# Adding the causal mask to the maxima with one full-height product a bank instead of four half-height ones

## Chip, cores and metric

The kernel runs on one core of a Trainium2 chip. The metric is device time in microseconds (us) of one execution. Engines are named as in the profile: PE is TensorE (PEld its weight loads), DVE is VectorE, ACT is ScalarE, POOL is GpSimd, SP issues transfers.

## What is computed

One transformer layer with adaptive layer norm: 8 sequences of 512 tokens, width 256, attention with 16 heads of 16, then a switch layer that sends each token to one of 8 experts. Only causal attention matters for this change:

```python
Q, K = _rope(Q, pos), _rope(K, pos)
scores = jnp.einsum('bhqd,bhkd->bhqk', Q, K) * scale
causal = jnp.tril(jnp.ones((S, S), dtype=bool))
scores = jnp.where(causal, scores, NEG_INF)
weights = jax.nn.softmax(scores, axis=-1)
attn = jnp.einsum('bhqk,bhkd->bhqd', weights, V)
```

## The kernel before

The kernel has three parts, one after the other: attention with everything up to the router's logits (to about 570 us), the routing, and the experts. The change lies in the attention part.

**Units and rounds.** A unit is four heads of one sequence; there are 32. Softmax takes the scores twice: once with queries on the partitions, only for each row's maximum, and once with keys on the partitions, with the maximum already folded into the operand, for the exponentials. Round U of the loop at L669 computes the maxima of unit V = U + 1 and the scores of unit U. A unit's maxima are made in six *shots*, and so are its scores; in a round they alternate, shot by shot. Shots 0 and 1 of the maxima take one pair of heads and 512 keys each, shots 2 and 3 one pair and 384 keys each, shot 4 both pairs and 256 keys, shot 5 both pairs and 128 keys. Before the loop stands a *lead*, which prepares five token tiles and makes the maxima of unit 0 with no scores between them.

**A shot of maxima** (`max_scores`). The two heads j of a pair lie in the lower and the upper 64 partitions of `q_t` and `k_t`. L538 multiplies each half on its own, into bank j of `ps_max`. Then L545 adds the causal mask to the last 128 keys of each row: a product of a 0/1 selection `tri_w` and a table `tri` of zeros and -1e30. It also uses 64 partitions per product, so a block of 128 x 128 is added in two sides of 64 keys, for two banks: four products a shot. In shots 4 and 5 a product covers both pairs of heads. The last one releases DVE, whose L960 reduces both banks to row maxima; the next shot's L538 waits for that, since `ps_max` exists once. Then come the score products of the same shot number (L572, also 64 partitions each, waiting for ACT), whose exponentials ACT makes at L799.

**What stands around it.** Each engine has its own program in a fixed order. On PE a round holds, in between the shots, for a later token tile the projections (L495, L496 behind shots 0 and 1; L503, L505 behind shot 2) and the transposes of its queries and keys (L514, L521), the weighting of values (L585), transposes of the values' sums (L599) and of the attention output (L605), and at its end the transposes that carry the maxima into `q_t` (L555), which ACT copies (L792) before the next round's first score product may start. On DVE a round holds the six reductions and, in between, the rotary products (L931, L937, waiting for L496), layer norm statistics, the residual and the softmax division. POOL writes the tables once in the lead (L391 to L412), between the reciprocal roots (L351) and the first rotation (L359, which waits for DVE's L937).

Of the kernel before, what the change touches and what calls it, by code (L numbers as in the profile page):

```python
# [7 lines left out]
BF16 = mybir.dt.bfloat16  # L8
I32 = mybir.dt.int32
ALU = mybir.AluOpType  # L10
# [7 lines left out]
P = 128  # L18
# [9 lines left out]
HW = 64  # L28
NEG = -1.0e30
# [30 lines left out]
def ge(eng, sem, count):  # L60

    if isinstance(count, int) and count <= 0:
        return
    eng.wait_ge(sem, count)


def build(nc, x, wq, bq, wk, bk, wv, bv, wo, bo, switch_w, switch_b, w1, b1, w2, b2, c, wmod,
          rope_cos, rope_sin, out):
    with ExitStack() as whole:
# [23 lines left out]
        def load_chunk(sp, n):  # L93
# [5 lines left out]
            else:  # L99
                sp.dma_start(raw.rearrange("p (f d) -> p f d", d=D),  # L100
                             w2_v[e][:, 4 * (c - 2):4 * (c - 1), :]).then_inc(sem(f"raw_loaded{n % N_RAW}"), 16)

        attention_part(nc, sem, x, wq, bq, wk, bk, wv, bv, wo, bo, c, wmod, rope_cos, rope_sin, switch_w, switch_b,
                       row_dram, mods_dram, logits, ident, sw_b, load_chunk)
        later = sb("later", [P, N_RAW - N_EARLY, F])
# [26 lines left out]
def attention_part(nc, sem, x, wq, bq, wk, bk, wv, bv, wo, bo, c, wmod, rope_cos, rope_sin, switch_w, switch_b,  # L132
                   row_dram, mods_dram, logits, ident, sw_b, load_chunk):
    with ExitStack() as ctx:
        def sb(name, shape, dt=F32):
            return ctx.enter_context(nc.sbuf_tensor(name, shape, dt))

        def bank(name):
            return ctx.enter_context(nc.psum_tensor(name, [P, 512], F32))

        def bank_pair(name):
            return ctx.enter_context(nc.psum_tensor(name, [P, 2, 512], F32))
# [3 lines left out]
        rows = sb("rows", [P, 2, QT, 2 * D])  # L146
# [37 lines left out]
        ones3 = sb("ones3", [3, P], BF16)  # L184


        tri_w = sb("tri_w", [P, 2, P], BF16)
        tri = sb("tri", [P, 2, HW], BF16)
        ps_a, ps_b = bank("ps_a"), bank("ps_b")
        ps_max, ps_sc = bank_pair("ps_max"), bank_pair("ps_sc")  # L190
        ps_pv, ps_nd = bank("ps_pv"), bank("ps_nd")
# [33 lines left out]
        idents_done, consts_done = sem("idents_done"), sem("consts_done")  # L225
# [22 lines left out]
        def place(n):  # L248

            return (n // QT) % 2, n % QT  # L250
# [76 lines left out]
        def _(pool):  # L327
# [4 lines left out]
            for m in (ident, ident16):  # L332
                nc.gpsimd.affine_select(out=m[:, :], in_=m[:, :], compare_op=ALU.not_equal, fill=1.0, base=0,
                                        pattern=[[-1, P]], channel_multiplier=1).then_inc(idents_done, 1)
# [13 lines left out]
            def rstd_of(T):  # L348

                pool.wait_ge(var_done, T + 1)  # L350
                nc.gpsimd.tensor_tensor(rstd[:, :], var_eps[:, :], neg_half[:, :], ALU.pow).then_inc(rstd_done, 1)  # L351
# [36 lines left out]

            rstd_of(0)
            rstd_of(1)  # L390
            nc.gpsimd.memset(tri_w[:, :, :], 0.0).then_inc(consts_done, 1)  # L391
            nc.gpsimd.memset(tri[:, :, :], 0.0).then_inc(consts_done, 1)
            pool.wait_ge(consts_done, 10)
            for j in range(2):
                half = slice(HW * j, HW * (j + 1))

                for side in range(2):
                    nc.gpsimd.affine_select(out=tri_w[half, side, :], in_=tri_w[half, side, :], compare_op=ALU.not_equal, fill=1.0,
                                            base=HW * side, pattern=[[-1, P]], channel_multiplier=1).then_inc(consts_done, 1)
                nc.gpsimd.affine_select(out=tri[half, :, :], in_=tri[half, :, :], compare_op=ALU.is_ge, fill=NEG, base=0,  # L400
                                        pattern=[[0, 2], [-1, HW]], channel_multiplier=1).then_inc(consts_done, 1)
            pool.wait_ge(consts_done, 16)
            for j in range(2):
                half = slice(HW * j, HW * (j + 1))

                nc.gpsimd.affine_select(out=tri[half, :, :], in_=tri[half, :, :], compare_op=ALU.is_ge, fill=NEG, base=HW - 2,
                                        pattern=[[0, 2], [0, HW]], channel_multiplier=-1).then_inc(consts_done, 1)
                for side, cols, fill in ((0, slice(0, P), 0.0), (1, slice(0, HW), 1.0), (1, slice(HW, P), 0.0)):
                    n = cols.stop - cols.start
                    nc.gpsimd.affine_select(out=tri_w[half, side, cols], in_=tri_w[half, side, cols], compare_op=ALU.is_ge, fill=fill,  # L410
                                            base=HW - 2, pattern=[[0, n]], channel_multiplier=-1).then_inc(consts_done, 1)
            pool.wait_ge(consts_done, 24)  # L412
            for T in range(LEAD):
                rotate(T)
                if T + 2 <= LEAD:
# [18 lines left out]
        def _(pe):  # L434
            mm = nc.tensor.matmul
# [37 lines left out]
            for k in range(KC):  # L473
                last = nc.tensor.transpose(ps_b[:, k * B:(k + 1) * B], c_silu[:, k * P:(k + 1) * P], ident[0:B, 0:B])
# [8 lines left out]
            def x_transposes(T, ps, divided=0):  # L483
                pe.wait_ge(xhat_done, T + 1)
                ge(pe, att_done, divided)
                for k in range(KC):
                    last = nc.tensor.transpose(ps[:, k * P:(k + 1) * P], xhat[:, k * P:(k + 1) * P], ident[:, :])
                last.then_inc(xt_ps, 1)
# [36 lines left out]
            def max_scores(V, s):  # L525
                par, g = place(V)
                qt, first, n = MAX_SHOTS[s]
                L = P * (qt + 1)
                if s == 0 and g == 0:
                    pe.wait_ge(qt_kept, V + QT)  # L530
                    pe.wait_ge(kt_kept, V + QT)

                ge(pe, max_done, NSHOT * V + s)
                for m in range(n):
                    pair = 2 * g + first + m
                    for j in range(2):
                        rows = slice(HW * j, HW * (j + 1))
                        mm(ps_max[:, j, m * L:(m + 1) * L], q_t[rows, par, pair, qt * P:(qt + 1) * P],  # L538
                           k_t[rows, par, pair, 0:L], start=(m == 0), stop=False, skip_group_check=True)
                for side in range(2):  # L540
                    for j in range(2):
                        rows = slice(HW * j, HW * (j + 1))
                        at = L - P + HW * side
                        o = ps_max[:, j, 0:n * L].rearrange("p (m l) -> p m l", m=n)[:, :, at:at + HW]
                        last = mm(o, tri_w[rows, side, :], tri[rows, 0:n, :], start=False, stop=(side == 1),  # L545
                                  skip_group_check=True)
                last.then_inc(max_ps, 1)

            def shift_rows(V):
# [111 lines left out]
            q_transposes(LEAD - 1, ps_b[:, :])  # L661
            k_transposes(LEAD - 1, ps_a[:, :])
            x_transposes(LEAD, ps_nd)
            pe.wait_ge(consts_done, 24)
            for s in range(NSHOT):
                max_scores(0, s)
            shift_rows(0)

            for U in range(NU):  # L669
                T, V, X, Z = U + LEAD, U + 1, U - QT, U - LAG  # L670
                for s in range(NSHOT):
                    if V < NU:
                        max_scores(V, s)
# [885 lines left out]
```

## Time and profile before

| what | value |
|---|---|
| median of 3 runs | 916.61 us (914.65 to 919.3) |
| the profiled execution | 917.86 us |
| its span, first to last instruction | 916.1 us |
| busy: PE / DVE / ACT / POOL | 728.0 / 666.5 / 474.8 / 384.6 us |
| mean granted TensorE clock | 0.924 |

A row of the timeline tells start, duration, engine, line, operation, tiles and shapes, how many like instructions were merged, and in brackets how long the engine had been idle and what ended that. `64*128` behind a matmul are the rows and columns of the array in use. Ends of matmuls are modelled and include the time to run out of the array, so the pace of PE is read from starts: from the start of one group to that of the next. Some matmul records can be missing.

### The profile page before, as it was taken

The numbers are of one execution on the slowest core, as the hardware profiler recorded it, in microseconds if no ns is written. First come the engines' busy times: TensorE is split into PE (matmuls) and PEld (weight loads), VectorE is DVE, ScalarE is ACT, GpSimd is POOL, SyncE is SP. The second block draws the span as 40 slices with busy tenths as digits, with TensorE's granted clock in tenths as the row PEclk, the third lists the DMA queues.
The fourth block names the chain that finished last, engine by engine and source line by source line (L and its number), as shares of the span: only waits on it lengthen the run. The fifth ranks groups of instructions, "written<-read, shape, count | busy, mean of one in ns | idle before, by whom it ended". The sixth has DMA issues, their size and how long they took to land. (4 is left out here: it accounts for less than half of the span.)

```text
span 916.1 us, 20086 instructions
## 1 busy us (share of the span) xinstructions
PE 728.0 (79%) x7220; PEld 431.3 (47%) x7220; DVE 666.5 (73%) x1273; ACT 474.8 (52%) x906; POOL 384.6 (42%) x493
## 2 busy tenths in 40 slices
PE   4948999999999999999998874100188999999994
PEld 3423444444445444444443332000166777777773
DVE  4756878888888888888887623997456667666774
ACT  1325666666666666666666542970343443444441
POOL 3312333454545454545454456980213332333231
PEclk9988999999999999999999987555599999999998
DMA  6064000003021030030110602673512322222200
GB/s 210 2 122 121 24 2 24 1 8 103 2 60 51 1 109 2 1 87 2 52 37 1 179 1 94 217 241 50 204 40 77 93 73 80 69 83 71 79 23 1
DMA packets 43148, 61.80 MB, mean 67 GB/s; under 512 B 8884, under 2 KB 33581, under 8 KB 43056
## 3 DMA queue, kind: packets, MB, share of 16 engines
q1 hardware_dynamic: 38064, 43.72, 16.6%
q0 software_dynamic: 4992, 16.81, 6.0%
q8 instruction: 64, 1.05, 0.5%
q14 instruction: 28, 0.23, 0.1%
HBM read 50.61 MB, written 17.74 MB: 75 GB/s over the span
## 5 line engine op out<-in xcount | busy, mean ns | idle before, releaser
L960 DVE TENSOR_REDUCE row_max<-ps_max 128x2 f32<-128x1024 f32 (+2 forms) x192 | 200.1, 1042 | 59.6 <-PE ps_max L545 56.9
L799 ACT ACTIVATE prob<-ps_sc 128x1024 f32<-128x1024 f32 (+1 forms) x192 | 169.2, 881 | 109.9 <-PE ps_sc L572 109.6
L368 POOL TENSOR_SCALAR_AFFINE_SELECT prob<-prob 128x512 f32<-128x512 f32 x128 | 84.3, 659 | 234.2 <-ACT prob L799 234.1
L1420 PE MATMUL ps_h<-tok_t,w_hi 128*128 128x128 f16 x1248 | 139.2, 221 | 2.8 <-issue 1.6
L1420 PEld LDWEIGHTS ps_h<-tok_t,w_hi 128*128 x1248 | 108.9, 98 | 43.8 <-issue 4.7
L1420 PE MATMUL ps_h<-tok_t,w_lo 128*128 128x128 f16 x624 | 121.8, 221 | 0.0
L1436 PE MATMUL ps_y<-w_both,hid_hi 128*128 x312 | 118.5, 381 | 0.9 <-DVE hid_lo L1500 0.9
L123 POOL DMA_INDIRECT slots<-row_dram,token x39 | 42.4, 1088 | 176.1 <-DVE y L1514 149.5
L1474 ACT ACTIVATE hid<-ps_h,b_t 128x128 f32<-128x128 f32 x312 | 88.8, 371 | 52.2 <-PE ps_h L1420 52.1
L585 PE MATMUL ps_pv<-prob,v_sb 128*32 128x512 f32 (+3 forms) x1024 | 96.8, 451 | 0.0
L538 PE MATMUL ps_max<-k_t,q_t 64*128 64x256 f16 (+3 forms) x512 | 69.5, 309 | 26.5 <-DVE row_max L960 24.4
L1438 PE MATMUL ps_y<-w_both,hid_lo 128*128 x312 | 85.1, 273 | 0.0
L572 PE MATMUL ps_sc<-q_t,k_t 64*128 64x256 f16 (+3 forms) x512 | 68.3, 304 | 19.4 <-ACT q_t L792 18.2
L1498 DVE CAST hid_hi<-hid 128x512 f16<-128x512 f32 x78 | 34.5, 442 | 63.9 <-ACT hid L1474 62.8
L538 PEld LDWEIGHTS ps_max<-k_t,q_t 64*128 64x128 f16 x512 | 20.1, 94 | 118.0 <-DVE row_max L960 88.5
L496 PE MATMUL ps_b<-w_qkv,h_t 128*128 128x512 f32 x120 | 71.4, 684 | 0.0
L1465 ACT ACTIVATE tok_t<-ps_x 128x256 f16<-128x256 f32 x39 | 14.9, 383 | 92.3 <-PE ps_x L1405 92.3
L1420 PEld LDWEIGHTS ps_h<-tok_t,w_lo 128*128 x624 | 61.5, 99 | 0.1
L359 POOL TENSOR_TENSOR rot<-rot_a,rot_b 128x512 f32<-128x512 f32 x32 | 40.5, 1265 | 40.7 <-DVE rot_b L937 40.7
L1500 DVE TENSOR_TENSOR hid_lo<-hid,hid_hi 128x512 f16<-128x512 f32 x78 | 54.1, 694 | 2.7
L768 ACT ACTIVATE k_t<-ps_a 128x1024 f16<-128x1024 f16 x30 | 30.7, 1023 | 44.2 <-PE ps_a L521 44.2
L1382 POOL DMA_INDIRECT out<-y,token x39 | 40.2, 1031 | 24.4 <-DVE y L1514 13.7
(266 smaller groups left out, 1448.3 us busy)
## 6 DMA issues: line engine op xcount, KB each, us to landing
early<-w SPq DMA_DIRECT2D x22, 512.0 KB, 3.6
row_dram<-rows SPq DMA_DIRECT2D x8, 1024.0 KB, 5.6
later<-w SPq DMA_DIRECT2D x10, 512.0 KB, 3.9
xs<-x SPq DMA_DIRECT2D x8, 512.0 KB, 3.9
rows<-x SPq DMA_DIRECT2D x8, 512.0 KB, 5.8
row_dram<-mods_dram SPq DMA_DIRECT2D x1, 4096.0 KB
mod_rows<-mods_dram SPq DMA_DIRECT2D x8, 384.0 KB, 10.0
prob<-wmod SPq DMA_DIRECT2D x1, 1536.0 KB, 9.7
```

What stands on the lines that cost most here:

```text
L368: nc.gpsimd.affine_select(out=diag, in_=diag, compare_op=ALU.is_ge, fill=0.0, base=0, pattern=[[0, HG], [1, P]], channel_multiplier=-1).th ...
L496: last = mm(ps, h_t[:, k, :], w_qkv[:, k, 0:2 * D], start=False, stop=(k == KC - 1))
L538: mm(ps_max[:, j, m * L:(m + 1) * L], q_t[rows, par, pair, qt * P:(qt + 1) * P], k_t[rows, par, pair, 0:L], start=(m == 0), stop=False, sk ...
L572: last = mm(ps_sc[:, j, m * L:(m + 1) * L], k_t[rows, par, pair, kb * P:(kb + 1) * P], q_t[rows, par, pair, kb * P:S], start=(m == 0), sto ...
L585: last = mm(ps_pv[32 * col:32 * col + 32, kb * P:S], v_sb[:, par, kb, HG * g + col, :], p_kb[:, j, m, :], start=(kb == 0), stop=(kb == QT ...
L799: nc.scalar.activation(p_kb[:, :, first * L:(first + n) * L], ps_sc[:, :, 0:n * L], ACT.Exp, scale=SCALE).then_inc(exp_done, 1)
L960: nc.vector.tensor_reduce(dst, ps_max[:, :, 0:n * L].rearrange("p j (m l) -> p j m l", m=n), AX.X, ALU.max).then_inc(max_done, 1)
L1420: last = mm(o, w[:, :, k, f, :][:, bass.ds(e, 1), :].rearrange("p e m -> p (e m)"), tok_t[:, j % 2, part, k, :], start=(n == 0 and f % HF ...
L1436: mm(ps_y[j % 2][:, :], hid_hi[:, j % 2, f, :], w2_both[:, :, f, :, :][:, bass.ds(e, 1), :, :].rearrange("p e a d -> p (e a d)"), start=Fa ...
L1438: last = mm(ps_y[j % 2][:, 0:D], hid_lo[:, j % 2, f, :], w2_both[:, :, f, 0, :][:, bass.ds(e, 1), :].rearrange("p e d -> p (e d)"), start= ...
L1474: ins = nc.scalar.activation(hid[:, j % 2, f, :], ps_h[j % 2][q][:, (f % HF) * P:(f % HF + 1) * P], ACT.Gelu_apprx_tanh, bias=b1_t[:, bass ...
L1500: nc.vector.tensor_tensor(hid_lo[:, j % 2, sl, :], hid[:, j % 2, sl, :], hid_hi[:, j % 2, sl, :], ALU.subtract).then_inc(lo_done, 1)
```

## The change

The two tables are replaced: `ident_bf` is a 128 x 128 identity and `later_keys` holds, twice side by side, a 128 x 128 block with -1e30 where the key comes after the query. One product with all 128 partitions adds the block to one bank, so a shot has two mask products, of 128 columns (shots 0 to 3) or 256 (shots 4 and 5), and no sides. POOL makes the tables with two selections instead of fourteen; the two memsets stay, and the tables take as many bytes as before. PE waits for a count of 12 instead of 24 before the first shot.

```diff
-        tri_w = sb("tri_w", [P, 2, P], BF16)
-        tri = sb("tri", [P, 2, HW], BF16)
+        ident_bf = sb("ident_bf", [P, P], BF16)
+        later_keys = sb("later_keys", [P, 2, P], BF16)
...
-            for j in range(2):
-                half = slice(HW * j, HW * (j + 1))
-
-                for side in range(2):
-                    nc.gpsimd.affine_select(out=tri_w[half, side, :], in_=tri_w[half, side, :], compare_op=ALU.not_equal, fill=1.0,
-                                            base=HW * side, pattern=[[-1, P]], channel_multiplier=1).then_inc(consts_done, 1)
...
-            pool.wait_ge(consts_done, 24)
+            nc.gpsimd.affine_select(out=ident_bf[:, :], in_=ident_bf[:, :], compare_op=ALU.not_equal, fill=1.0, base=0,
+                                    pattern=[[-1, P]], channel_multiplier=1).then_inc(consts_done, 1)
+            nc.gpsimd.affine_select(out=later_keys[:, :, :], in_=later_keys[:, :, :], compare_op=ALU.is_ge, fill=NEG, base=0,
+                                    pattern=[[0, 2], [-1, P]], channel_multiplier=1).then_inc(consts_done, 1)
+            pool.wait_ge(consts_done, 12)
...
-                for side in range(2):
-                    for j in range(2):
-                        rows = slice(HW * j, HW * (j + 1))
-                        at = L - P + HW * side
-                        o = ps_max[:, j, 0:n * L].rearrange("p (m l) -> p m l", m=n)[:, :, at:at + HW]
-                        last = mm(o, tri_w[rows, side, :], tri[rows, 0:n, :], start=False, stop=(side == 1),
-                                  skip_group_check=True)
+                for j in range(2):
+                    o = ps_max[:, j, 0:n * L].rearrange("p (m l) -> p m l", m=n)[:, :, L - P:L]
+                    last = mm(o, ident_bf[:, :], later_keys[:, 0:n, :], start=False, stop=True, skip_group_check=True)
                 last.then_inc(max_ps, 1)
```

In PE's program, in a full round, shots 1 and 2 and what stands behind them; first before, where everything between L621 and L496, and again between L496 and L599, uses 64 partitions (L538 maxima, L545 mask, L572 scores):

```order
L621 MATMUL ps_nd<-ident,rows 128x128 x2
L538 MATMUL ps_max<-k_t,q_t 128x512 x2
L545 MATMUL ps_max<-tri,tri_w 128x64 x4
L572 MATMUL ps_sc<-q_t,k_t 128x512 x2
L496 MATMUL ps_b<-w_qkv,h_t 128x512
L538 MATMUL ps_max<-k_t,q_t 128x384 x2
L545 MATMUL ps_max<-tri,tri_w 128x64 x4
L572 MATMUL ps_sc<-q_t,k_t 128x384 x2
L599 MATMUL ps_nd<-ident,u_sb 128x128 x4
```

The same place after (maxima now at L524, mask at L528, scores at L554):

```order
L603 MATMUL ps_nd<-ident,rows 128x128 x2
L524 MATMUL ps_max<-k_t,q_t 128x512 x2
L528 MATMUL ps_max<-later_keys,ident_bf 128x128 x2
L554 MATMUL ps_sc<-q_t,k_t 128x512 x2
L482 MATMUL ps_b<-w_qkv,h_t 128x512
L524 MATMUL ps_max<-k_t,q_t 128x384 x2
L528 MATMUL ps_max<-later_keys,ident_bf 128x128 x2
L554 MATMUL ps_sc<-q_t,k_t 128x384 x2
L581 MATMUL ps_nd<-ident,u_sb 128x128 x4
```

Nothing has moved; the mask's group has two products of 128 columns where it had four of 64, and it stands with 128 partitions between two groups of 64.

## Rows read from the trace of the kernel before

**Rows 1.** Page, 40 slices of the span: busy tenths of PE, granted clock in tenths.

```profile
PE   4948999999999999999998874100188999999994
PEclk9988999999999999999999987555599999999998
```

**Rows 2.** Busy time by stretch: bounds, length, PE, PEld, DVE, ACT, POOL, clock, DMA, GB/s.

```profile
110.00:528.00 418.00, 381.20 (x3821) 193.32 (x3821) 345.52 (x671) 267.14 (x412) 199.46 (x283) 1.00 0.14 40
```

**Rows 3.** The mask's line L545: count, ns least/median/most, first and last start, forms.

```profile
L545 PE MATMUL ps_max<-tri,tri_w x768: 187/191/312, 59.1 to 528.2; 64*128 64x64 bf16 x128, 64*128 64x128 bf16 x64
```

**Rows 4.** Timeline of PE, one round (V = 17): from its start through shot 2.

```profile
311.23 0.61 PE L555 MATMUL ps_sc<-ident,q_aug 128*128 128x128 f16 x8
311.77 0.39 PE L538 MATMUL ps_max<-k_t,q_t 64*128 64x512 f16 x2
...
312.79 0.39 PE L572 MATMUL ps_sc<-q_t,k_t 64*128 64x512 f16 x2 [0.57 <-ACT q_t L792]
...
315.06 0.39 PE L538 MATMUL ps_max<-k_t,q_t 64*128 64x512 f16 x2
315.29 0.22 PE L545 MATMUL ps_max<-tri,tri_w 64*128 64x64 bf16 x4
315.34 0.38 PE L572 MATMUL ps_sc<-q_t,k_t 64*128 64x512 f16 x2
315.65 1.13 PE L496 MATMUL ps_b<-w_qkv,h_t 128*128 128x512 f32 x2
316.92 0.34 PE L538 MATMUL ps_max<-k_t,q_t 64*128 64x384 f16 x2
317.08 0.24 PE L545 MATMUL ps_max<-tri,tri_w 64*128 64x64 bf16 x4
317.14 0.34 PE L572 MATMUL ps_sc<-q_t,k_t 64*128 64x384 f16 x2
317.42 0.66 PE L599 MATMUL ps_nd<-ident,u_sb 128*128 128x128 f32 x4
```

**Rows 5.** Timeline of PE, the same round: shot 4, and the f16 transposes behind shot 5.

```profile
321.44 0.39 PE L538 MATMUL ps_max<-k_t,q_t 64*128 64x256 f16 x4 [0.61 <-DVE row_max L960]
321.66 0.27 PE L545 MATMUL ps_max<-tri,tri_w 64*128 64x128 bf16 x4
321.77 0.38 PE L572 MATMUL ps_sc<-q_t,k_t 64*128 64x256 f16 x4
322.09 0.44 PE L605 MATMUL ps_nd<-ident,att 128*128 128x128 f32 x2
...
324.88 0.61 PE L514 MATMUL ps_b<-ident,q_aug 128*128 128x128 f16 x8
325.33 0.61 PE L521 MATMUL ps_a<-ident,k_aug 128*128 128x128 f16 x8
```

**Rows 6.** Waits from 157 to 466 us (20 rounds): total us, times, longest.

```profile
PE ps_sc L572 <- ACT q_t L792: 11.5, 20, 0.6
PE ps_max L538 <- DVE row_max L960: 11.2, 20, 0.7
```

**Rows 7.** Timeline of DVE, the same round, from the reduction of shot 1.

```profile
315.55 1.23 DVE L960 TENSOR_REDUCE row_max<-ps_max 128x2 f32<-128x1024 f32 x1 [1.28 <-PE ps_max L545]
316.82 0.69 DVE L931 TENSOR_TENSOR rot_a<-ps_b,cos_t 128x512 f32<-128x512 f32 x1
318.09 0.95 DVE L960 TENSOR_REDUCE row_max<-ps_max 128x2 f32<-128x768 f32 x1
```

**Rows 8.** Timeline of PE, other rounds: V = 19, 2, 29, and the lead.

```profile
352.41 0.39 PE L538 MATMUL ps_max<-k_t,q_t 64*128 64x256 f16 x4 [0.25 <-DVE row_max L960]
...
96.58 0.29 PE L538 MATMUL ps_max<-k_t,q_t 64*128 64x128 f16 x4 [0.32 <-DVE row_max L960]
...
498.17 0.34 PE L538 MATMUL ps_max<-k_t,q_t 64*128 64x384 f16 x2 [1.20 <-DVE row_max L960]
...
60.86 0.39 PE L538 MATMUL ps_max<-k_t,q_t 64*128 64x512 f16 x2 [1.57 <-DVE row_max L960]
```

**Rows 9.** Timeline of POOL in the lead: the first rotation behind the tables.

```profile
25.37 1.27 POOL L359 TENSOR_TENSOR rot<-rot_a,rot_b 128x512 f32<-128x512 f32 x1 [0.32 <-DVE rot_b L937]
```

More of the change, by code:

```diff
@@ L390, in _ @@
             rstd_of(1)
-            nc.gpsimd.memset(tri_w[:, :, :], 0.0).then_inc(consts_done, 1)
-            nc.gpsimd.memset(tri[:, :, :], 0.0).then_inc(consts_done, 1)
+            nc.gpsimd.memset(ident_bf[:, :], 0.0).then_inc(consts_done, 1)
+            nc.gpsimd.memset(later_keys[:, :, :], 0.0).then_inc(consts_done, 1)
             pool.wait_ge(consts_done, 10)
-            for j in range(2):
-                half = slice(HW * j, HW * (j + 1))
-                for side in range(2):
-                    nc.gpsimd.affine_select(out=tri_w[half, side, :], in_=tri_w[half, side, :], compare_op=ALU.not_equal, fill=1.0,
-                                            base=HW * side, pattern=[[-1, P]], channel_multiplier=1).then_inc(consts_done, 1)
-                nc.gpsimd.affine_select(out=tri[half, :, :], in_=tri[half, :, :], compare_op=ALU.is_ge, fill=NEG, base=0,
-                                        pattern=[[0, 2], [-1, HW]], channel_multiplier=1).then_inc(consts_done, 1)
-            pool.wait_ge(consts_done, 16)
-            for j in range(2):
[L404 to L411, printed above, removed]
-            pool.wait_ge(consts_done, 24)
+            nc.gpsimd.affine_select(out=ident_bf[:, :], in_=ident_bf[:, :], compare_op=ALU.not_equal, fill=1.0, base=0,
[3 more added lines that the diff above has]
+            pool.wait_ge(consts_done, 12)
             for T in range(LEAD):
@@ L539, in max_scores @@
                            k_t[rows, par, pair, 0:L], start=(m == 0), stop=False, skip_group_check=True)
-                for side in range(2):
-                    for j in range(2):
-                        rows = slice(HW * j, HW * (j + 1))
-                        at = L - P + HW * side
-                        o = ps_max[:, j, 0:n * L].rearrange("p (m l) -> p m l", m=n)[:, :, at:at + HW]
-                        last = mm(o, tri_w[rows, side, :], tri[rows, 0:n, :], start=False, stop=(side == 1),
-                                  skip_group_check=True)
+                for j in range(2):
+                    o = ps_max[:, j, 0:n * L].rearrange("p (m l) -> p m l", m=n)[:, :, L - P:L]
+                    last = mm(o, ident_bf[:, :], later_keys[:, 0:n, :], start=False, stop=True, skip_group_check=True)
                 last.then_inc(max_ps, 1)
@@ L663, in _ @@
             x_transposes(LEAD, ps_nd)
-            pe.wait_ge(consts_done, 24)
+            pe.wait_ge(consts_done, 12)
             for s in range(NSHOT):
```

## Prediction

> **What bounds the kernel now.** I begin with the page's slices: through the attention rounds PE stands at nine tenths, with its clock at the upper of its two levels, 2.4 GHz [rows 1]. The view of stretches says the same of 110 to 528 us: PE is busy 381.2 of 418 us, DVE 345.5 [rows 2]. So PE is nearly the bound, and what is added to it arrives in the time unless PE stood idle there. The third look is at the idle itself. In a full round PE waits twice: 0.57 us before the scores of shot 0, for ACT's copy of the shifted queries, and 0.61 us before the maxima of shot 4, for DVE's reduction [rows 4, 5]. Over 20 rounds these make 11.5 and 11.2 us [rows 6], so hardly a wait is left elsewhere. Everything else in the round is paced by PE.
>
> **What a mask costs now.** It has 768 products, four in each of 192 shots [rows 3]. Their own durations, 191 ns, include the way out of the array; the pace is in the starts. In shot 2 the mask starts at 317.08 and the scores at 317.14: four products take 0.06 us, since two of them, one in each half of the array, run at once [rows 4]. In shot 4, with twice the columns, 321.66 to 321.77, 0.11 us [rows 5]. It is cheap, and the reason is visible: from L538 through L545 to L572 all products use 64 rows, and nothing lies between their starts but columns.
>
> **What the new products cost.** *Columns.* A full-height f16 product of 128 columns takes (325.33 - 324.88) / 8 = 0.056 us [rows 5]. Two cannot share the array, so 0.11 us where 0.06 stood: +0.05 in shots 0 to 3. For 256 columns there is no full-height 16-bit row; four half-height ones, two at a time, take 0.22 us in shot 4 (321.44 to 321.66), 0.11 a pair [rows 5]. Two in turn: 0.22 where 0.11 stood, +0.11 in shots 4 and 5.
>
> *Changes of height.* This is the larger term. The new mask stands with 128 rows between two groups with 64, so every shot has one change into full height and one out of it that it did not have. Into full height: two products of 512 columns hold the array 0.23 us when a half-height group follows (315.06 to 315.29), 0.31 when full-height L496 follows (315.34 to 315.65), 0.08 more; for 384 columns it is 0.16 against 0.28 (L599 behind), 0.12 more; for shot 4, 0.22 against 0.32 (L605 behind), 0.10 more [rows 4, 5]. I take 0.10. Out of it: eight transposes take 0.45 us when like ones follow, 0.54 when half-height L538 follows (311.23 to 311.77), so 0.09 [rows 4, 5]. That last row has the very kinds of operands that the change puts in a row. Together 0.19 us a shot.
>
> The Trainium skill (TensorEngine Tiling (Array Packing), Tiling Modes, Key Properties) says that changing the tiling mode drains TensorE, while changing the tile alone does not; this rule speaks against the change. The trace agrees, with 0.08 to 0.12 us for each change of height and none between half-height groups; the page gives no time, so no sum follows from it.
>
> So a shot costs 0.24 us more (0 to 3) or 0.30 (4 and 5), a unit 4 x 0.24 + 2 x 0.30 = 1.56 us.
>
> **What of it is hidden.** *Shot 0.* Its scores wait 0.57 us for ACT, whose copies start from L555, ahead of the mask [rows 4]. The 0.24 lies inside that wait: hidden, in all 31 rounds. If ACT were 0.33 us quicker that cover would be gone.
>
> *Shots 2 and 3.* From the mask of shot 1 to the wait at shot 4 PE gains 0.09 (out of shot 1's mask) + 2 x 0.24 = 0.57 us, against an idle of 0.61. But that idle ends with DVE, which is busy without a break from the reduction of shot 1 at 315.55; its next instruction, the rotary product at 316.82, comes 0.04 us after that reduction and needs L496 [rows 7], and L496 moves by 0.09. So I put 0.10 us back: 0.47 hidden. DVE's reduction of shot 2 starts at 318.09, 0.77 us behind the end of its mask (317.08 + 0.24), so the later masks do not hold DVE up there.
>
> *Shots 1, 4 and 5.* No idle stands there, so 0.15 of shot 1 and 0.30 + 0.30 go into the round. A round grows by 1.56 - 0.24 - 0.47 = 0.85 us. What is late next is PE itself: both its waits have shrunk, to 0.33 and about 0.1.
>
> **The sum.** Of the 22 full rounds (V = 6 to 27), 17 are of this kind: 14.5 us. In every fourth PE has more work behind shot 1, so the idle at shot 4 is 0.25 [rows 8] or, once, nothing: 1.56 - 0.24 - 0.25 = 1.07, five times, 5.4. In the four rounds V = 2 to 5 the wait stands at shot 5, 0.32 us, for the reduction of shot 4 [rows 8]; that starts when the mask ends and moves along, so it hides only the 0.09 behind the mask: 1.23 x 4 = 4.9. In the last four the idle stands before shots 2 and 3 (1.20 us in front of shot 2 [rows 8]), again for reductions that start at a mask's end; it hides the two changes out of the masks: 1.14 x 4 = 4.6. In the lead PE and DVE take turns (1.57 us idle before shot 1 [rows 8]), and the mask lies in that chain without its change out: 4 x 0.15 + 2 x 0.21 = 1.0; with a longer last product, and some shots at the lower clock, I take 1.4. The round V = 1 is partly at the lower clock too: 1.6, between 1.2 and 2.4.
>
> POOL's twelve saved selections give nothing: the rotation behind them waited 0.32 us more for DVE [rows 9]. The transfers do not change, and the parts behind the attention only start later. All in all 14.5 + 5.4 + 4.9 + 4.6 + 1.4 + 1.6 = 32.4 us. Against the profiled execution, 917.86 us (1.8 of them outside the span): 950.3. The median of the runs lies 1.25 us below that execution, so I say 950.
>
> **Bounds.** A change of height at 0.08 instead of 0.095 takes 192 x 2 x 0.015 = 6 us off the shots, of which some 4 would have been seen: 946. If the idle at shot 4 hides nothing, 17 x 0.47 + 4 x 0.25 = 9 us come on top: 959. The forecast's own range is 942 to 961.
>
> **Rivals.** *Nothing is hidden.* Both waits keep their length, because ACT and DVE come later by as much as PE does. Then it is 1.56 x 32 = 50 us, 968. For it: DVE is at 345.5 of 418 us [rows 2] and its reductions start from masks. Against it: ACT's copy does not depend on a mask, and DVE has 0.77 us of room at shot 2. It decides if a reduction of shot 2 or 3 comes to wait for its mask.
>
> *Only columns count.* If the full-height identity can be loaded while half-height products still run, the changes cost nothing: 0.05 or 0.11 a shot, 0.42 a unit. Shots 0, 2 and 3 hide 0.15 of it in the 17 full rounds (0.27 x 17) and shot 0 hides 0.05 in the others (0.37 x 15): 10 us, 928. Against it stand all the rows on changes of height, f16 and f32, in both directions; for it only that none of them has a bf16 identity just behind half-height products.
>
> *Products, not columns, are what PE pays: faster.* Half as many products and weight loads. With four in 0.06 us (0.015 each) or in 0.11 (0.03 each), two fewer save 0.03 in shot 1 and 0.06 in each of shots 4 and 5; shots 0, 2 and 3 give theirs to PE's waits. 0.15 x 31 = 5 us, 912 on the scale of the median. It decides if a group's time goes by its count of products. Against it: the same count of four takes 0.06 us with 64 columns and 0.11 with 128 [rows 4, 5], so columns set it. The Trainium skill (TensorEngine Tiling (Array Packing), Performance Considerations, Instruction Overhead) has a product of one column take as long as one of 60, which would speak for fewer and larger ones; no row here has so few columns.
>
> That the change does not do what it says is excluded: PE's program has two mask products with 128 rows in every shot.
>
> **How the numbers follow.** Forecast 0.77, only columns 0.12, nothing hidden 0.08, faster 0.03. The likeliest gives 950. Its own range holds nearly all of its 0.77; stretching it to 938 to 964 takes in mixtures with the two neighbours (some of the changes cheaper, some of the waits not shrinking) and holds 8 in 10. A measurement of this kernel can tell about 0.5%, 4.6 us, from no change. Slower by more than that are the first three cases, 0.97 together, less 0.01 for a case of columns alone that falls short of it: 0.96. The fourth stands at the border, 912 against 916.6, so its 0.03 and that 0.01 are shared: same 0.02, faster 0.02.
>
> **What would show it.** In the profile after, from the start of a mask to that of the scores 0.20 us or more in shots 1 to 3, where 0.06 stood, and 0.26 from the start of L538's 384 columns to the mask, where 0.16 stood. Full rounds of 16.3 us instead of 15.5. PE's wait before the scores of shot 0 near 0.33, before shot 4 near 0.1. The forecast is wrong if the mask starts without a gap behind the half-height products, if the wait at shot 4 stays at 0.6, or if DVE waits for a mask at shots 2 and 3.

## The result and the profile after

The changed kernel takes 948.03 us in the median of 9 runs (945.84 to 955.47), the kernel before 917.09 in 10 runs: a ratio of 1.035, 95% interval 1.0324 to 1.0377. It is slower by 31 us. The profiled execution's span is 947.1 us.

The page's slices of the changed kernel: busy tenths of PE and the granted clock.

```profile
PE   4859999999999999999999887200079999998994
PEclk8968999999999999999999898555589999999998
```

As in [rows 1], PE is at nine tenths through the attention rounds, at the upper of its two clock levels; there are only more such slices. The stretch of the rounds (columns as in [rows 2]):

```profile
110.00:540.00 430.00, 410.16 (x3354) 189.90 (x3346) 338.14 (x652) 259.00 (x400) 193.32 (x274) 0.99 0.10 30
```

PE was busy 381.2 of 418 us before and is busy 410.2 of 430 now. The mask's own line has half the products, 384 for 768 in [rows 3]:

```profile
L528 PE MATMUL ps_max<-later_keys,ident_bf x384: 218/230/421, 56.9 to 559.1; 128*128 128x128 bf16 x128, 128*128 128x256 bf16 x64
```

The timeline of PE in the same round, V = 17; L537, L524, L528 and L554 are L555, L538, L545 and L572 of [rows 4, 5].

```profile
325.47 0.61 PE L537 MATMUL ps_sc<-ident,q_aug 128*128 128x128 f16 x8
326.01 0.39 PE L524 MATMUL ps_max<-k_t,q_t 64*128 64x512 f16 x2
...
327.03 0.39 PE L554 MATMUL ps_sc<-q_t,k_t 64*128 64x512 f16 x2 [0.41 <-ACT q_t L774]
...
329.30 0.39 PE L524 MATMUL ps_max<-k_t,q_t 64*128 64x512 f16 x2
329.62 0.29 PE L528 MATMUL ps_max<-later_keys,ident_bf 128*128 128x128 bf16 x2
329.84 0.39 PE L554 MATMUL ps_sc<-q_t,k_t 64*128 64x512 f16 x2
...
331.32 0.34 PE L524 MATMUL ps_max<-k_t,q_t 64*128 64x384 f16 x2
331.59 0.29 PE L528 MATMUL ps_max<-later_keys,ident_bf 128*128 128x128 bf16 x2
331.81 0.34 PE L554 MATMUL ps_sc<-q_t,k_t 64*128 64x384 f16 x2
...
335.94 0.39 PE L524 MATMUL ps_max<-k_t,q_t 64*128 64x256 f16 x4 [0.19 <-DVE row_max L942]
336.27 0.39 PE L528 MATMUL ps_max<-later_keys,ident_bf 128*128 128x256 bf16 x2
336.59 0.39 PE L554 MATMUL ps_sc<-q_t,k_t 64*128 64x256 f16 x4
...
341.83 0.33 PE L537 MATMUL ps_sc<-ident,q_aug 128*128 128x128 f16 x3
```

Before, the next round began here:

```profile
326.71 0.61 PE L555 MATMUL ps_sc<-ident,q_aug 128*128 128x128 f16 x8
```

In shot 2 the mask starts 0.27 us behind the maxima, where 0.16 stood, and the scores 0.22 behind the mask, where 0.06 stood. In shot 4 it is 0.33 and 0.32 for 0.22 and 0.11. So a shot costs 0.27 more with 128 columns here, and 0.32 with 256; by the medians over V = 8 to 26 it is 0.26 and 0.31. From L537 to the next round's L537 (325.47 to 341.83) it is 16.36 us; from L555 to L555 (311.23 to 326.71) it was 15.48.

The weight loads (PEld) show what else has changed around the mask; shot 2, first before, then after:

```profile
316.93 0.27 PEld L545 LDWEIGHTS ps_max<-tri,tri_w 64*128 64x128 bf16 x4
...
331.58 0.11 PEld L528 LDWEIGHTS ps_max<-later_keys,ident_bf 128*128 128x128 bf16 x2 [0.17 <-issue]
```

Before, the mask's first load began 0.15 us ahead of its first product (317.08), right behind the start of the maxima (316.92); now it begins with that product (331.59). In the medians of the attention rounds it is 0.16 us ahead before and 0.004 after.

The waits over the same 20 rounds as in [rows 6], now from 162 to 490 us:

```profile
PE ps_sc L554 <- ACT q_t L774: 8.3, 20, 0.4
PE ps_max L524 <- DVE row_max L942: 3.1, 16, 0.3
```

The wait at shot 4 has fallen from 11.2 us to 3.1; PE now works where it stood. DVE in that round, against [rows 7]:

```profile
329.95 1.23 DVE L942 TENSOR_REDUCE row_max<-ps_max 128x2 f32<-128x1024 f32 x1 [1.27 <-PE ps_max L528]
331.32 0.69 DVE L913 TENSOR_TENSOR rot_a<-ps_b,cos_t 128x512 f32<-128x512 f32 x1 [0.15 <-PE ps_b L482]
...
332.60 0.95 DVE L942 TENSOR_REDUCE row_max<-ps_max 128x2 f32<-128x768 f32 x1
...
334.94 0.95 DVE L942 TENSOR_REDUCE row_max<-ps_max 128x2 f32<-128x768 f32 x1
```

The rotary product now waits 0.15 us for L482, the projection behind shot 1, which the change out of shot 1's mask has delayed; it stood 0.04 us behind the reduction before. The reductions of shots 2 and 3 (332.60, 334.94) start without a wait for their masks; of these forty in V = 8 to 27 one waits, that of shot 3 in V = 27, as it did before.

The difference of the two spans by stretch, cut at the start of each unit's first maxima:

| stretch | before | after | difference |
|---|---|---|---|
| up to the maxima of unit 0 | 58.8 | 56.4 | -2.4 |
| lead's maxima, V = 0 | 11.7 | 13.6 | +2.0 |
| V = 1 | 15.5 | 16.5 | +1.0 |
| V = 2 to 5 | 55.8 | 59.4 | +3.6 |
| V = 6 to 27 | 340.0 | 360.6 | +20.6 |
| V = 28 to 30 | 37.1 | 42.2 | +5.1 |
| V = 31, to the last score product | 22.4 | 23.6 | +1.2 |
| the rest: routing, experts | 374.8 | 374.8 | 0.0 |

### The profile page after: what moved, and what is told of

Its sections match the earlier page's. It is cut to its first block and busy times, and to the rows that moved or that the text cites. A ratio compares the mean times of both kernels' runs of the same rounds, so it can differ in the third digit from the quotient of the medians.

```text
span 947.1 us, 19298 instructions
## 1 busy us (share of the span) xinstructions
PE 777.6 (82%) x6836; PEld 433.8 (46%) x6836; DVE 670.5 (71%) x1273; ACT 475.3 (50%) x906; POOL 382.3 (40%) x481
## 5 line engine op out<-in xcount | busy, mean ns | idle before, releaser
L567 PE MATMUL ps_pv<-prob,v_sb 128*32 128x512 f32 (+3 forms) x1024 | 97.4, 453 | 0.0
L524 PE MATMUL ps_max<-k_t,q_t 64*128 64x256 f16 (+3 forms) x512 | 70.3, 312 | 14.9 <-DVE row_max L942 14.5
L554 PE MATMUL ps_sc<-q_t,k_t 64*128 64x256 f16 (+3 forms) x512 | 69.6, 310 | 14.1 <-ACT q_t L774 13.3
L482 PE MATMUL ps_b<-w_qkv,h_t 128*128 128x512 f32 x120 | 71.8, 687 | 0.0
L524 PEld LDWEIGHTS ps_max<-k_t,q_t 64*128 64x128 f16 x512 | 20.1, 94 | 106.2 <-DVE row_max L942 76.2
L528 PE MATMUL ps_max<-later_keys,ident_bf 128*128 128x128 bf16 (+1 forms) x384 | 63.2, 248 | 0.0
```

What stands on the lines that cost most here:

```text
L482: last = mm(ps, h_t[:, k, :], w_qkv[:, k, 0:2 * D], start=False, stop=(k == KC - 1))
L528: last = mm(o, ident_bf[:, :], later_keys[:, 0:n, :], start=False, stop=True, skip_group_check=True)
L554: last = mm(ps_sc[:, j, m * L:(m + 1) * L], k_t[rows, par, pair, kb * P:(kb + 1) * P], q_t[rows, par, pair, kb * P:S], start=(m == 0), sto ...
L567: last = mm(ps_pv[32 * col:32 * col + 32, kb * P:S], v_sb[:, par, kb, HG * g + col, :], p_kb[:, j, m, :], start=(kb == 0), stop=(kb == QT ...
```

## The experiments

All are timed in three rounds beside the kernel before, whose median was 916.8 us for the first four and 917.5 for the last two. "Round" is the commonest length of a full round in the profile, 15.49 us before and 16.37 in the changed kernel.

| kernel | us | ratio, 95% interval | round | against before |
|---|---|---|---|---|
| e1, full-height mask ahead of the maxima | 935.99 | 1.0216 (1.0188 to 1.0243) | 15.96 | +0.47 |
| e2, changes of height alone | 945.07 | 1.0324 (1.0293 to 1.0356) | 16.14 | +0.65 |
| e3, columns alone | 924.86 | 1.0096 (1.0067 to 1.0126) | 15.77 | +0.28 |
| e4, no mask | 909.33 | 0.9928 (0.9906 to 0.9949) | 15.26 | -0.23 |
| e5, new mask in shots 0, 2, 3 | 927.36 | 1.0118 (1.0095 to 1.0142) | 15.55 | +0.06 |
| e6, new mask in shots 1, 4, 5 | 942.37 | 1.0281 (1.0257 to 1.0305) | 16.37 | +0.88 |

The theory on trial: what the change costs is two changes of the array's height a shot and the lost sharing of the array by two halves, less what fits into PE's two waits. Its rivals: columns alone; a full-height mask product that is dear in itself; a loss that lands wherever it arises, with nothing hidden.

### e1: the same products in another place

```diff
+                for j in range(2):
+                    o = ps_max[:, j, 0:n * L].rearrange("p (m l) -> p m l", m=n)[:, :, L - P:L]
+                    mm(o, ident_bf[:, :], later_keys[:, 0:n, :], start=True, stop=False, skip_group_check=True)
                 for m in range(n):
...
-                for j in range(2):
-                    o = ps_max[:, j, 0:n * L].rearrange("p (m l) -> p m l", m=n)[:, :, L - P:L]
-                    last = mm(o, ident_bf[:, :], later_keys[:, 0:n, :], start=False, stop=True, skip_group_check=True)
```

> The changed kernel with the two mask products ahead of the shot's half-height maxima instead of behind them; the same products and the same output. Theory (a change of height costs about 0.1 us, plus columns): in shots 0 to 3 the mask now follows full-height work, so no new change of height is left there; in shots 4 and 5 one is left, between the 32-column products of the values and the mask. A full round grows over the kernel before by 0.06 (shot 1) + 0.21 + 0.21 = 0.5 us, the total by about 16 us: 933. Rival 1 (a full-height mask product is dear wherever it stands): as the changed kernel, 948. Rival 2 (columns alone): 927 here and no change of height seen in the trace of the changed kernel.

It took 936 us, 3 above the 933 of the theory, and a full round grew by 0.47, 0.5 expected. The timeline of PE in e1, one round, shots 1 and 4 (mask L522, maxima L527, scores L554):

```profile
307.60 0.28 PE L522 MATMUL ps_max<-later_keys,ident_bf 128*128 128x128 bf16 x2
307.81 0.39 PE L527 MATMUL ps_max<-k_t,q_t 64*128 64x512 f16 x2
308.03 0.38 PE L554 MATMUL ps_sc<-q_t,k_t 64*128 64x512 f16 x2
...
314.12 0.39 PE L522 MATMUL ps_max<-later_keys,ident_bf 128*128 128x256 bf16 x2 [0.49 <-DVE row_max L942]
314.45 0.39 PE L527 MATMUL ps_max<-k_t,q_t 64*128 64x256 f16 x4
314.68 0.38 PE L554 MATMUL ps_sc<-q_t,k_t 64*128 64x256 f16 x4
```

From the maxima to the scores it is 0.22 us in shot 1 again, as for two half-height groups in a row. The same 384 products, moved by one place, cost 12 us less. So what costs is the place between two half-height groups, not the product. What is left, 19 us, is put down to columns and, in shots 4 and 5, to the one change more between the 32-column products of the values (L567), the mask and the maxima; that division is worked out, not tested by itself.

### e2: changes of height alone

```diff
+        zeros = sb("zeros", [P, 8], F16)
...
+            nc.gpsimd.memset(zeros[:, :], 0.0).then_inc(consts_done, 1)
...
+                mm(ps_max[:, 0, 0:8], ident16[:, :], zeros[:, :], start=False, stop=False, skip_group_check=True)
                 for side in range(2):
```

> The kernel before with one more product per shot between its maxima and its half-height mask: full height, 8 columns, the identity times zeros, so that nothing but two changes of height (and 8 columns) is added. Theory: 0.20 us a shot, 1.2 a unit, of which shot 0 hides 0.2 and shots 1 to 3 about 0.4 in the wait at shot 4: 0.6 us a full round, 22 us in all: 939. Columns alone: 917 to 919. If the whole loss of the changed kernel came with the changes of height: 948.

945 us: 28 us for one product of 8 columns a shot, more than the 22 expected. The timeline of PE in e2, shot 2 of a round:

```profile
313.44 0.34 PE L540 MATMUL ps_max<-k_t,q_t 64*128 64x384 f16 x2
313.71 0.18 PE L542 MATMUL ps_max<-zeros,ident 128*128 128x8 f16 x1
313.82 0.23 PE L548 MATMUL ps_max<-tri,tri_w 64*128 64x64 bf16 x4
313.89 0.33 PE L575 MATMUL ps_sc<-q_t,k_t 64*128 64x384 f16 x2
```

0.27 us to the product instead of 0.16, and 0.11 from it to the mask: 0.22 us for a product with next to no columns. The full rounds grew by 0.65 and 0.6 was expected; V = 6 to 27 make 15.1 of the 25 us by which the span of its profiled execution (the quickest of the four, 942.87 us) is longer. The excess in the trace lies outside them: V = 2 to 5 +4.2, V = 28 to 31 +6.7, the latter with two rounds in which the clock was at its lower level for part of the time (granted 0.78 and 0.88).

### e3: columns alone

```diff
-                for side in range(2):
+                for side, table in ((0, zeros), (1, zeros), (0, tri), (1, tri)):
...
-                        last = mm(o, tri_w[rows, side, :], tri[rows, 0:n, :], start=False, stop=(side == 1),
+                        last = mm(o, tri_w[rows, side, :], table[rows, 0:n, :], start=False, stop=(table is tri and side == 1),
```

> The kernel before with its group of four half-height mask products made twice, the first time with a table of zeros: twice the mask columns and no change of height. Theory: 0.06 us more in shots 0 to 3, 0.11 in shots 4 and 5; 0.28 in a full round after what the waits hide, about 10 us in all: 927. If changes of height are the whole loss: 917 to 919. If columns are: 940 or more.

925 us, 927 expected; a full round grew by exactly the 0.28 of the working. Columns alone are 8 of the 31 us. By the medians, changes of height and columns come to more than the whole (28 and 8 against 31). That they use the same waits does not explain it, for then the two alone would come to less. In the full rounds, all at the upper clock level, the misfit is small, 0.65 and 0.28 against 0.88, and by the spans of the profiled executions it is 25.0 and 6.8 against 31.0. Part of it is that e2's stand-in costs 0.22 us a shot and the bare changes 0.19 (below); the rest of the misfit of the medians stays open.

### e4: what the mask cost before

```diff
-                for side in range(2):
-                    for j in range(2):
...
-                        last = mm(o, tri_w[rows, side, :], tri[rows, 0:n, :], start=False, stop=(side == 1),
-                                  skip_group_check=True)
```

> The kernel before without any mask on the maxima (left out: the mask products; each row's maximum is then taken over the keys behind it in its block too; the exponentials are cleared of those keys as before). Theory: what the half-height mask costs is its 0.06 us in shot 1 and 0.11 in shots 4 and 5, the rest lies in waits: 0.28 us a round, 9 us in all: 908. Rival (the mask is hidden as a whole, since DVE or ACT set the pace): 916.

909 us; the half-height mask costs 7.5 us, 9 expected, and 0.23 us a full round, 0.28 expected. So the most that any cheaper mask could have gained here is 0.8%. The kernel is the fastest of all, but not the same computation: a row's maximum may belong to a later key of its block, and where that key lies far above the others, the row's exponentials get too small. It fits only data whose scores lie close together.

### e5 and e6: which shots pay

```diff
+                if s in (0, 2, 3):
+                    for j in range(2):
+                        o = ps_max[:, j, 0:n * L].rearrange("p (m l) -> p m l", m=n)[:, :, L - P:L]
+                        last = mm(o, ident_bf[:, :], later_keys[:, 0:n, :], start=False, stop=True, skip_group_check=True)
+                else:
+                    for side in range(2):
...
```

(In e6 the shots are 1, 4 and 5. Both kernels make both sets of tables.)

> The full-height mask in shots 0, 2 and 3 alone, the half-height one in shots 1, 4 and 5; both sets of tables are made. Theory (what a shot loses is hidden where PE waits later in the round): shot 0 hides in the wait for ACT, shots 2 and 3, 0.48 us, in the 0.61 us wait at shot 4, and L496 behind shot 1 does not move, so nothing is put back: 0 in 17 full rounds, 0.23 in five, 0.3 to 0.5 in the eight before and behind, about 5 us in all: 922. Rival (a shot's loss lands wherever it stands; these three shots have 0.72 of 1.56 us of a unit): 46% of the 31 us, 931.

> The other half: the full-height mask in shots 1, 4 and 5 alone. Theory: these stand in the open, 0.15 + 0.30 + 0.30, and 0.1 comes back through L496: 0.85 us in a full round as in the changed kernel, 0.75 elsewhere, 26 us in all: 943. Rival (by share): 54% of 31 us, 934.

e6 took 942 us, 943 expected: the three shots in the open bring 25 of the 31 us, and every round from V = 8 to 26 takes 16.37 us, the common length in the changed kernel. In e5 the common full round grew by 0.06 us, though half of all shots have the new mask: hidden, as said. Yet e5 took 927, 5 us above its expectation of 922 and nearer to the 931 of its rival, so its total alone does not decide between the two; the rounds do. In the trace two rounds in four are longer, 15.91 and 15.84 us, where one, by 0.23, was expected: V = 6 to 27 grew by 4.6 us instead of 1.2. One of those, in the timeline of ACT, PE and its weight loads in e5 (V = 12, shots 4 and 5; scores L586):

```profile
247.15 0.38 ACT L766 ACTIVATE v_sb<-ps_a 128x256 f32<-128x256 f32 x1 [0.27 <-PE ps_pv L599]
247.52 0.38 PE L586 MATMUL ps_sc<-q_t,k_t 64*128 64x256 f16 x4
...
248.47 1.01 ACT L813 ACTIVATE prob<-ps_sc 128x1024 f32<-128x1024 f32 x1
...
249.13 0.28 PE L559 MATMUL ps_max<-tri,tri_w 64*128 64x128 bf16 x4
249.53 0.11 PEld L586 LDWEIGHTS ps_sc<-q_t,k_t 64*128 64x128 f16 x4 [0.30 <-ACT prob L813]
249.81 0.09 PEld L625 LDWEIGHTS ps_nd<-bias,ones 3*128 3x128 bf16 x1 [0.16 <-ACT att_t L787]
```

PE waits here for ACT's exponentials of shot 4 (248.47) and for its next copy. The same places in the kernel before had no wait. The exponentials start 0.95 us behind the scores that they need (247.52), where it was 0.42 before (244.34 to 244.76): ACT's copies of the values and of the rotated rows stand before them, and the first of these (247.15) waits for PE's products of the values, L599, behind shot 3. So in the rounds around those with more PE work, delay in shots 2 and 3 seems to reach PE again by way of ACT. I did not take that apart further.

## Why the prediction was right

*The bound.* It held: PE was the bound in the full rounds and what was added to it arrived, less its waits. e5 and e6 show the division, 0.06 and 0.88 us in the common round for the two halves of the change. One slip lies in the last step of the sum: 950.3 less 1.25 is 949, not 950, and the 968 and 928 of two rivals are on the scale of the profiled execution.

*Columns.* The 0.05 and 0.11 us were nearly right: 0.06 and 0.12 by the medians of the changed kernel, and e3 gave 0.28 us a round. What was not in the sum: behind a change of height the second of two like products follows after 0.066 us (128 columns) or 0.120 (256), by the median of their starts in the trace of the changed kernel, where 0.056 and 0.11 were taken.

*Changes of height.* Taken as 0.10 in and 0.09 out, they measure 0.096 each by the medians of the starts: 0.266 us from 384 columns of maxima to the mask against 0.170 before, and 0.152 from the mask's last product to the scores against 0.056 between like products. A shot cost 0.26 and 0.31 instead of 0.24 and 0.30. The rows of the kernel before, of other lines and other types, carried over to within 0.01 us. The Trainium skill (TensorEngine Tiling (Array Packing), Tiling Modes, Key Properties) says that changing the tiling mode, and not just the tile, drains TensorE. The trace agrees: e2's product has 8 columns and costs 0.22 us. What fills the 0.096 us is not separated: at each of the two changes the first weight load starts with its product instead of ahead of it, and such a load takes 0.094 to 0.096 us in the median, so a load that is no longer hidden would account for as much. No run tells this from the emptying of the array.

*What is hidden.* Shot 0: from L537 to the first scores it is 1.56 us (325.47 to 327.03), as it was (311.23 to 312.79), so all of its loss went into the wait. (The wait as listed shrank by 0.16 only, to 0.41 where 0.33 was forecast, since it is counted from the modelled end of the mask.) Shots 2 and 3: the wait at shot 4 fell from 0.61 to 0.19 us, and for the 0.10 put back the gap before the rotary product grew from 0.04 to 0.15. The starts in V = 17, counted from the round's start, bear the sum out term by term: the maxima of shot 2 are 0.16 us later than before (0.15 forecast for shot 1), those of shot 4 another 0.10 (the 0.10 put back), and shots 4 and 5 add 0.62 (0.60). A full round of the common kind grew by 0.88, 0.85 predicted, one in four by 1.09 (15.49 to 16.58), 1.07 predicted; V = 6 to 27 together by 20.6, 19.9 predicted.

*Mis-sized terms.* The round V = 1 gave 1.0 instead of 1.6 us, below the 1.2 that was its lower bound. The rounds V = 2 to 5 gave 3.6 instead of 4.9. In V = 2 the part from shot 5 to the next shot 0 grew from 3.08 (96.58 to 99.66) to 3.14 us (97.94 to 101.08) although shot 5 itself lost over 0.3. Two waits that the prediction had not counted took most of it. In the kernel before:

```profile
96.70 0.28 PE L545 MATMUL ps_max<-tri,tri_w 64*128 64x128 bf16 x4
96.92 0.29 PE L572 MATMUL ps_sc<-q_t,k_t 64*128 64x128 f16 x4
97.29 0.61 PE L514 MATMUL ps_b<-ident,q_aug 128*128 128x128 f16 x8
```

The scores start 0.22 us behind the mask, where it is 0.11 in full rounds, and the transposes of the queries 0.37 behind the scores, with no projection of the output in between. In the changed kernel these are 0.33, as in its full rounds, and 0.22 (98.15, 98.48, 98.70): 0.11 and 0.15 us of idle PE have been filled. The first wait was for ACT's exponentials of shot 4, which end at 96.86; what the second was for was not taken apart.

The last four units, V = 28 to 31, gave 6.3 instead of 4.6. One of them, V = 29, grew by 3.7 us. The stretches of V = 29 and V = 30 in the kernel before, then of V = 29 in the changed kernel (the granted clock is the third figure from the end):

```profile
493.80:505.90 12.10, 9.64 (x113) 4.53 (x113) 8.67 (x14) 7.40 (x12) 5.81 (x9) 1.00 0.01 1
505.90:518.90 13.00, 10.90 (x110) 5.02 (x109) 8.77 (x14) 7.31 (x12) 5.62 (x9) 0.87 0.62 133
...
519.70:535.40 15.70, 13.71 (x99) 5.07 (x97) 8.61 (x14) 7.40 (x12) 5.72 (x9) 0.78 0.01 1
```

The granted clock of V = 29 is 0.78 in the changed kernel and was 1.00, so part of it ran at the lower level of 1.2 GHz. The kernel before had such a stretch one round later, 0.87 in V = 30, and that round grew by 0.2 us only; V = 28 and V = 31 grew by 1.2 each. The lead gave 2.0 instead of 1.4, but began 2.4 us earlier, at 56.4 us; in the experiments it began at 57.2 to 58.2, in e1, with the changed kernel's tables, at 58.2, so this is no term of the change that the runs could settle. These misses nearly cancel, which is luck: 31.0 us of span against 32.4.

*Rivals.* Columns alone: refuted by e3 (8 us) and e2. Nothing hidden: refuted by e5's common round, by the shorter wait at shot 4 and by the reductions of shots 2 and 3, which do not wait for their masks; e5's total, nearer to its own rival, shows that less is hidden in some rounds. Products, not columns, as the price: refuted, since halving them cost time in every shot; and e4 shows that this rival could have gained 7.5 us at most. A full-height product dear in itself: refuted by e1.

## What to carry to other kernels

A product's price on TensorE depended here on its neighbours: two full-height products between half-height ones paid two changes of height, 0.19 us, beside 0.06 us of columns. Before merging half-height products into fewer full-height ones, look at the starts around them; if the merged product can stand beside full-height work, part of that price goes (12 of 31 us in e1), though here not all, because two halves of the array at once had been twice as fast. In the common round a loss was paid only where the engine didn't wait later in the same round (e5, e6), so sort losses by place before adding them up.

## What had not been expected of the hardware

The height of the array could be changed for a product of 8 columns only at 0.22 us in all, and the two mask products behind a change into full height start 0.066 us apart (128 columns, median) where the same pair behind full-height work in e1 starts 0.056 apart. The price of a change did not hang on the type: f16 in e2, bf16 in the changed kernel. Nor does it take a change of height: in the kernel before, with 128 rows on both sides, the first product of the values (L585, 32 columns of the array) starts 0.149 us behind the last f16 transpose (L521, 128 columns), in the median, and transposes follow each other after 0.056.
